# Seven 512-column fill-in products taken out of the softmax attentions of a four-layer conditioned transformer

## The edit

Two fill-ins fewer between the transposition and the keys' product in block 0, and one fewer there in block 2. Between the values' product and the scores, two fewer in block 0 (none is left), one fewer in block 2 (one left), and one fewer in block 3 (none left). Nothing else is touched.

```diff
-        ("norm", 2, "m"): 2, ("norm", 3, "a"): 0, ("norm", 3, "m"): 5, ("modulate", 0, "a"): 3,
-        ("modulate", 0, "m"): 1, ("modulate", 1, "s"): 2, ("modulate", 2, "a"): 2, ("modulate", 2, "m"): 1,
-        ("modulate", 3, "m"): 0, "scores": 2, "sums": 2,
+        ("norm", 2, "m"): 2, ("norm", 3, "a"): 0, ("norm", 3, "m"): 5, ("modulate", 0, "a"): 1,
+        ("modulate", 0, "m"): 1, ("modulate", 1, "s"): 2, ("modulate", 2, "a"): 1, ("modulate", 2, "m"): 1,
+        ("modulate", 3, "m"): 0, "scores": 1, "sums": 2,
...
-                keep_warm(IDLE["scores"] - (layer == 3), 4)
+                keep_warm(IDLE["scores"] if layer == 2 else 0, 4)
```

## The program it belongs to

```python
h = norm(x) * (1 + scale(c)) + shift(c)
q, k, v = h @ wq, h @ wk, h @ wv                  # 16 heads of 8
p = softmax(einsum('qhd,khd->hqk', q, k) / sqrt(8))
x = x + gate * (einsum('hqk,khd->qhd', p, v) @ wo)
h = norm(x) * (1 + scale2(c)) + shift2(c)
x = x + gate2 * (act(h @ w1 + b1) @ w2 + b2)
```

## The kernel as it stood

| | before |
|---|---|
| time, median of 3 runs | 73.88 us (73.61 to 74.45) |
| the profiled execution's own time | 73.85 us |
| its span, core 0 (slowest) | 71.1 us |
| spans of cores 0 to 7 | 71.1, 70.9, 70.9, 70.7, 68.6, 70.4, 71.0, 70.8 us |
| mean granted TensorE clock of cores 0 to 7 | 1.000, 1.000, 1.000, 1.000, 1.000, 0.999, 0.976, 1.000 |
| TensorE busy, core 0 | 58.5 us (82%) |
| VectorE, ScalarE, GpSimd busy, core 0 | 31.6, 37.5, 26.5 us |
| fill-in products, core 0 | 47, 14.5 us busy |
| DMA | 4.83 MB, nearly all before 24 us |

### Its profile

One profiled execution on the slowest core, in us unless ns is written; L12 is line 12 of the kernel. 1 busy time (PEld: TensorE's weight loads), 2 busy tenths in 40 slices (PEclk: granted clock), 3 DMA queues, 4 the chain that ended last, 5 costly groups with the idle time before them and its releaser, 6 DMA issues.

```text
span 71.0 us, 1286 instructions; the slowest of 8 cores (68.6 to 71.1 us)
## 1 busy us (share of the span) xinstructions
PE 58.5 (82%) x477; PEld 36.8 (52%) x477; DVE 31.6 (45%) x88; ACT 37.5 (53%) x80; POOL 26.5 (37%) x57
## 2 busy tenths in 40 slices
PE   5939788997599959998697889989879769993970
PEld 2316324584479919863573246657645226442960
DVE  3233898034240346452328995151026991104330
ACT  3580546629826351812735566796675376680630
POOL 1850487149543140025824871020043774004000
PEclk9999999999975799999999999999999999999999
DMA  0685899999997000000000000000000000000001
GB/s 2 92 204 130 150 140 207 206 292 313 298 318 279 20 0 0 0 5 0 5 0 5 0 9 0 0 0 0 0 0 0 0 9 0 0 0 0 0 0 37
DMA packets 2518, 4.83 MB, mean 68 GB/s; under 512 B 464, under 2 KB 1232, under 8 KB 2512
## 3 DMA queue, kind: packets, MB, share of 16 engines
q1 hardware_dynamic: 2304, 4.73, 26.4%
q10 hardware_dynamic: 144, 0.02, 0.2%
q0 software_dynamic: 64, 0.00, 0.1%
HBM read 4.69 MB, written 0.07 MB: 67 GB/s over the span
## 4 chain that ended last, share of the span: by engine, by line
PE 35%; DMA 20%; DVE 16%; issue 9%; ACT 6%; POOL 5%; SPq 5%; POOLq 1%
PE psum L674 32%; DMA w<-weights 20%; DVE neg_max L595 6%; PE psum L692 3%; SPq L285 2%; POOL max_diag L350 2%; POOL rstd L315 2%; ACT L406 2%; DVE max_diag L599 2%; DVE hT L567 2%; DVE xhat L548 2%; DVE xhat L534 1%; DVE bn L536 1%; ACT x L451 1%; POOLq L93 1%
## 5 line engine op out<-in xcount | busy, mean ns | idle before, releaser
L674 PE MATMUL psum<-const-bfloat16-1.0 128*128 128x512 bf16 x47 | 14.5, 413 | 0.8 <-PEq L1009 0.8
L406 ACT ACT_TABLE_LOAD x11 | 14.1, 1283 | 1.3 <-PEq L1009 1.2
L350 POOL TENSOR_TENSOR max_diag<-const,neg_max 128x256 fp32r<-128x256 f32 x12 | 9.5, 792 | 2.7 <-DVE neg_max L595 2.7
L315 POOL TENSOR_TENSOR rstd<-base,minus_half 128x1 f32<-128x1 f32 x6 | 3.4, 559 | 16.9 <-DVE base L544 8.5
L595 DVE TENSOR_REDUCE neg_max<-psum 128x4 f32<-128x512 f32 x12 | 8.0, 684 | 0.5 <-PE psum L674 0.5
L674 PE MATMUL psum<-max_diag,ones_r 128*128 128x512 f32 x12 | 5.7, 471 | 1.7 <-POOL max_diag L350 1.6
L674 PEld LDWEIGHTS psum<-const-bfloat16-1.0 128*128 128x128 bf16 x47 | 5.1, 113 | 3.6 <-issue 2.4
L420 ACT ACTIVATE probsT<-psum 128x512 f32<-128x512 f32 x8 | 4.8, 597 | 3.6 <-PE psum L674 3.5
L674 PE MATMUL psum<-hT,w 128*128 128x128 f32 x32 | 5.5, 318 | 0.9 <-DVE hT L567 0.8
L674 PEld LDWEIGHTS psum<-hT,w 128*128 128x128 f32 x32 | 4.5, 216 | 2.0 <-DVE hT L567 2.0
L674 PEld LDWEIGHTS psum<-max_diag,ones_r 128*128 128x128 f32 x12 | 2.2, 186 | 6.3 <-issue 3.5
(11 more groups left out here) (131 smaller groups left out, 100.6 us busy)
## 6 DMA issues: line engine op xcount, KB each, us to landing
w<-weights SPq DMA_DIRECT2D x3, 512.0 KB, 11.0
w<-weights SPq DMA_DIRECT2D x3, 256.0 KB, 8.2
w<-weights SPq DMA_DIRECT2D x2, 384.0 KB, 9.9
wide<-wide_rows SPq DMA_DIRECT2D x1, 576.0 KB, 7.8
w<-weights SPq DMA_DIRECT2D x1, 320.0 KB, 6.3
w<-weights SPq DMA_DIRECT2D x1, 192.0 KB, 3.9
const<-constants SPq DMA_DIRECT2D x1, 136.0 KB, 3.0
w<-weights SPq DMA_DIRECT2D x1, 128.0 KB, 3.8
```

Of the source, the lines that this page charges most:

```text
L315: nc.gpsimd.tensor_tensor(rstd[:, :], base[:, :], minus_half[:, :], ALU.pow).then_inc(rstd_ready, 1)
L350: nc.gpsimd.tensor_tensor(max_diag[:, r, second_half, :], per_head(ident), per_column_of(neg_max[:, r, second_half]), ALU.mult).then_inc(d ...
L406: nc.scalar.preload_act_table_set(functions)
L674: return nc.tensor.matmul(out, lhsT, rhs, start=start, stop=stop)
```

## On the chip

The kernel now needs 3.8% more time.

The kernel became slower: 76.96 us (median of 4 runs, 76.52 to 77.76) against 74.16 us before in the same comparison (4 runs, 73.61 to 74.83), ratio 1.0383, 95% interval 1.0272 to 1.0494. Ratios here leave out executions in which one die clearly lagged the other, which a few late cores on one die can bring about by themselves; medians and counts of cores take every execution, and where the two differ both are given.

What follows compares the result with a forecast made beforehand. On late-rising cores block 0's row of maxima and diagonals sets the pace, and fill-ins delay it. 73.88 us less 1.2 gained plus 0.4 charged for a later rise and cores such as core 6 gives 73.1 us, range 72.2 to 75.2.

Steps and rivals of the forecast that it cites:

- Where fill-ins hold up a successor: Block 0: without its four fill-ins the keys' product could start 0.43 us earlier, scores gain 0.78 us more, together some 1.2 us.
- Blocks 2 and 3 bring nothing: Scores of blocks 2 and 3: fill-ins there are already out of the way, so removing those three gains nothing.
- The price of a later rise: Block 0: new pauses may delay TensorE's full rate; transposed scores at half rate have about 1 us slack; 0.4 us charged.
- The named way to the other side: Block 0: rise missed twice on some core, sums and values (2.63 us) at half rate, about 75.3 us; slower overall 0.24.

## Afterwards

### Why the prediction was wrong

The main cause of the slowdown is TensorE's rate in block 0. The four fill-ins taken out there had, besides making it wait, kept it busy without a pause from the first weights to the scores, and with them every core of the profile had reached the full rate (2.4 GHz) by about 10 us. Without them most cores ran block 0 at the half rate (1.2 GHz), six of the eight in the profile until about 21 to 22 us: the transposed scores took 2.09 us instead of 1.14, each group of sums or values 0.65 instead of 0.42, and the output projection of block 0 began at 22.55 us on the slowest core instead of 18.70. That is 3.85 us, of which 0.21 us is a later arrival of the first weights, against 3.6 us by which the slowest core's span grew. Leaving out those four alone took 77.34 us (73.65 before); leaving out only the other three took 73.85. The change with two fill-ins put back at a place where they keep TensorE busy behind the scores was 1.0% slower than before, not 3.8%.

Point by point:

- **Where fill-ins hold up a successor.** I said that only block 0's do, and that without them the scores and the maxima behind them start 1.2 us earlier on a core that rises late. Right in kind: measured from the start of the first product with weights, the scores started 1.04 us earlier (3.90 against 4.94 us) and the maxima 0.77 us (4.70 against 5.47).
- **Blocks 2 and 3 bring nothing.** Right within 1%: with only those three out the ratio was 1.0049 (interval 1.0002 to 1.0095).
- **The price of a later rise.** Here it failed. I wrote that the pauses might delay the rise, and charged 0.4 us, because the transposed scores "would then run at half rate. They have about 1 us of slack". That slack was sized too large. Before the change TensorE was idle for 0.67 us between the transposed scores and the first shift, the product that adds the maxima to them. And the transposed scores wait for the queries by head from GpSimd, so they started only 0.34 us earlier, not 1.2, and then took 0.95 us more. With that nearly the whole gain was gone: the first shift came at 12.33 us against 12.25. The charge stopped there, where the real cost began. On the slowest cores the shifts, sums, values and gates behind were at half rate too, and TensorE was the path for 8.09 us on end. From the first shift to the output projection the slowest core needed 10.22 us instead of 6.45, so this part alone cost 3.8 us.
- **Likely and unlikely were exchanged.** The named way to the other side, a rise missed for longer at 75.3 us, was the true mechanism, and all outcomes slower than before together had a chance of 0.24. It was the ordinary case: 18 of 32 cores had spans of 73 us or more, and since the slowest of eight cores makes the time, a far smaller share would have done. Its price was short as well. I set 2.6 us for the last sums and values against a full gain of 1.2 us. But the chain of waits before the change had another 1.05 us of TensorE on the path just ahead of them, the shifts ahead of that became the path too, and of the gain 0.13 us was left at the first shift (7.02 against 7.15 us, counted from the first weights).
- **The rows held a warning.** At their first product with weights, near 5 us, six of the eight cores before the change were still at half rate (0.98 or 0.99 us for it) and two at full rate (0.58 us). The six were thus still to rise when the fill-ins in question came. I saw this and priced it as a correction instead of as the first question.

The Trainium skill, "TensorE: Matmul & The Clock Gate", section "What's actually happening", says that the throttled state is the default and that activity releases it. By that rule a fill-in on an array at half rate is part of the release and not only a wait; the runs here agree (74.50 us with two put back behind the scores, 76.96 without).

It stays open what decides between a rise and a miss. Either pair of block 0's fill-ins alone could go at no cost to the median (74.02 us without those ahead of the keys' product, 73.65 us without those ahead of the scores, ratios within 0.7% of 1 by their intervals), though 1 and 2 of 80 cores then had a span of 73 us or more. Both together cost 2.4 us in the fastest run and 3.7 us on the median. No run tells apart how much TensorE works, how many pauses it has and how long they are. Nor is TensorE's own work all that counts: on two cores of the changed kernel it agreed within 0.03 us from the start to 13.4 us, and one had risen by then, the other rose some 9 us later. The 1.0% that remains with two put back was not taken apart either; up to half of it may belong to the three fill-ins of blocks 2 and 3 (0.5% with only those out).

### What to carry to other kernels

Before taking a fill-in out because something waits behind it, find out at which rate TensorE runs at that place, on every core: if it has not yet risen, the fill-in may be what makes it rise, and its removal must be priced with all matrix work up to the next rise at the durations of the half rate (here 1.5 to 1.8 times as long). Where a fill-in stands in the way, try it at the next place where TensorE waits for something slower, rather than deleting it; here that took back three quarters of the loss, but did not beat the kernel before. And judge by the share of cores that go wrong: with eight of them, one late core in an execution is the time.

### What the runs showed of the hardware that was not expected

- The granted clock read 1.000 on core 2 while its TensorE work took 1.5 to 1.8 times as long up to 22 us (2.09 against 1.14 us, 0.65 against 0.42 us). It read 0.50 only on cores of this profile that had risen and fallen again. The duration of a product of known shape is the safer reading.
- Cores that had risen early could fall within block 0: cores 1, 4, 5 and 7 of the changed kernel were at full rate at their first product with weights (0.58 us), and at half rate from 7.5 to 8 us until 21 to 22 us; core 6 fell near 7.2 us and was back by 18 us. Their pauses in that stretch were 0.36 us ahead of the keys' product and at most 0.34 us ahead of the scores. In the profile with only block 0's four fill-ins out, cores 0, 2, 6 and 7 had the same two pauses and stayed up (1.14 us for the transposed scores), and core 5 had them and fell.
- The same work did not always bring the same rate. Cores 0 and 3 of the changed kernel had the same TensorE timeline within 0.03 us up to 13.4 us, and then a group of sums took 0.42 us on one and 0.65 us on the other. The pause ahead of the first weights does not sort the cores either: before the change core 2 had 0.45 us and was at half rate behind it, core 6 had 1.09 us and was at full rate.
- TensorE's busy share rose when it became the problem: on core 2 it was busy for 3.44 of 4.00 us from 10 to 14 us, on core 0 before for 2.95. A high share at half rate is no sign of more work done.
